# Four graph layers on eight cores: plain fp32 products in the GAT and GCN layers, both degree scales in the GCN matrix, new orders

## The chip, the cores and the metric

The kernel runs as one program on all 8 cores of one Trainium2 chip (two dies of four cores). Each core has its own 8 graphs and its own copy of the weights, and the cores exchange nothing. The metric is the time of the slowest core in microseconds (us) on the device.

Engines: PE is TensorE's matmul stream and PEld its weight loads, DVE is VectorE, ACT is ScalarE, POOL is GpSimd, SP issues the DMAs. Every engine works through its own instructions strictly in order and waits only for semaphores.

## The reference

`x` is 64 graphs of 128 nodes with 256 features; `adj` is a 128 x 128 matrix per graph, part of it zero. Four layers follow each other; after each comes `x = layernorm(x + layer(x))`:

- **Layer 0, hypergraph convolution twice.** `h = relu(P (x W1) + b1)` with 512 features and `P = Dinv H Binv H^T`, layer norm of `h`, then `P (h W2) + b2 + x`.
- **Layer 1, GAT.** `Wh = x W`; scores `Wh a1 + (Wh a2)^T`, leaky relu, masked where `adj <= 0.5`, softmax over the source axis, `h' = attention Wh`, then elu.
- **Layer 2, GCN.** `A` is `adj != 0` with ones on its diagonal and `dinv = rsqrt(deg)`. The layer is `tanh(dinv_i * sum_j A_ij dinv_j (x W)_j + b)`.
- **Layer 3, adjacency attention.** `q`, `k`, `v` from `x`, a weight per node `w_i = q_i . (adj (k mask))_i / 16`, softmax over the nodes, and `softmax(w) * v`.

## The kernel before, in words

Each core takes its 8 graphs as four groups `g` = 0 to 3 of two graphs `q`, and all four groups are in flight at once. PSUM is one tile `ps` of 8 banks, two for each group. Every step is a small function of `g` with explicit semaphore waits. What sets the order of the work are four lists written out by hand, `PE_ORDER`, `DVE_ORDER`, `ACT_ORDER` and `POOL_ORDER`: entries such as `wh:2` (step `wh` of group 2) are issued in exactly that sequence. A step that waits holds everything behind it on its engine.

The steps of one group, in the order of its data (the engine behind the step):

- Preparation: `HT_of` (DVE, the nonzero pattern), `HTB_of` (POOL), `S_product` (PE), `S_of` (ACT), `D_rows` (PE), `PT_of` (DVE), `deg_rsqrt` (POOL, `dinv`).
- Layer 0: `px`, `h` (PE), `r_of`, `r_high`, `r_sq` (ACT), `y`, `ss` (PE), `h_mean2`, `h_var`, `h_rstd`, `y_of`, `py` (PE), `v0` (DVE, with the norm's statistics), `scale0` (POOL, the norm's factors), `norm0` (one graph on DVE, one on ACT).
- Layer 1: `x1T` (PE, transposes), `x1_high` (ACT) and `x1_low` (DVE), `wh` (PE), `wh_cols` (ACT), `wh1_rows` (PE), `score_of` (ACT), `leaky` (DVE), `e_exp` (ACT), `e_rec` (DVE), `wh_scaled` (ACT), `hp` (PE), `h_neg`, `h_exp` (ACT), `v1` (DVE), `v1_sum` (POOL), `v1_stat` (DVE), `scale1` (POOL), `norm1`.
- Layer 2: `nx` (PE, X times `ATd`), `nx_high` (ACT), `nx_low` (DVE), `agg` (PE, times the weights), `agg_b` (DVE), `tanh` (ACT), `v2_sum` (POOL), `v2_stat` (DVE), `scale2` (POOL), `norm2`.
- Layer 3: `x3T`, `x3_high`, `x3_low`, `z`, `u`, `v`, `uz` (DVE), `wrow`, `w_max`, `p_exp`, `p_row`, `pcols`, `p_cols`, `v3`, `scale3`, `norm3`, and the store.

**Split products.** A product of two fp32 factors is done in three f32r matmuls. Each factor is split in a high part (a copy rounded to f32r, on ACT) and a low part (what is left, by a subtraction on DVE or POOL), and high*high, high*low and low*high are added up in PSUM (`split_product`, line 290 of the profile). `wh`, `agg`, `u` and `v` are such products of the turned activations, 2 chunks x 3 matmuls x 2 graphs for each; `h` and `y` (line 389) are too. The weights' parts are made once: `GAT_high`, `GCN_high` on ACT (lines 765, 769), `GAT_low`, `GCN_low` on POOL (958, 962). Products such as `hp` (443), `py` (403) and `z` (472) are plain fp32: one matmul instruction for each, which the profile shows as two records.

**Degrees.** `ATd_of` (ACT, line 807) scales the GCN pattern by `dinv` per partition; that is one of the two factors. The other is a scalar of the partition after `agg`, in `agg_b` (DVE, line 695), which also adds the bias row and writes to SBUF, from where `tanh` reads.

Of the kernel before, what the change touches and what calls it, by code (L numbers as in the profile page):

```python
# [7 lines left out]
    warm:0 warm:1 warm:2 Dn_cols:0 S_product:0 Dn_cols:1 warm:3 warm:4 S_product:1 D_rows:0 Dn_cols:2 D_rows:1 px:0  # L8
    px:1 D_rows:2 S_product:2 h:0 warm:5 px:2 wa_product W2_sums Dn_cols:3 h:1 D_rows:3 qk_product y:0 ss:0 S_product:3
    h:2 px:3 py:0 y:1 ss:1 h:3 py:1 x1T:0 y:2 ss:2 wh:0 x1T:1 wh1_rows:0 py:2 y:3 ss:3 wh:1 x1T:2 wh1_rows:1 py:3 hp:0  # L10
    hp:1 wh:2 x1T:3 wh1_rows:2 wh:3 nx:0 wh1_rows:3 hp:2 agg:0 nx:1 hp:3 agg:1 nx:2 x3T:0 z:0 agg:2 u:0 nx:3 z:1 wrow:0
    x3T:1 agg:3 u:1 v:0 pcols:0 wrow:1 x3T:2 v:1 z:2 pcols:1 x3T:3 u:2 z:3 u:3 wrow:2 v:2 wrow:3 pcols:2 v:3 pcols:3
"""
DVE_ORDER = """
    const mask_of:0 loops HT_of:0 HT_of:1 mask_of:1 HT_of:2 D_inv:0 HT_of:3 D_inv:1 PT_of:0 PT_of:1 mask_of:2 D_inv:2
    px_low:0 W1_low W2_sum PT_of:2 px_low:1 wa_cols W2_center r_low_front:0 D_inv:3 px_low:2 PT_of:3 h_var:0 y_of:0
    r_low_front:1 v0:0 px_low:3 h_var:1 norm0:0 y_of:1 r_low_front:2 v0:1 smask_cols r_low_front:3 x1_low:0 mask_of:3
    h_var:2 norm0:1 y_of:2 leaky:0 v0:2 e_rec:0 x1_low:1 norm0:2 h_var:3 y_of:3 leaky:1 v0:3 e_rec:1 x1_low:2 v1:0
    norm0:3 v1_stat:0 v1:1 x1_low:3 leaky:2 norm1:0 e_rec:2 v1_stat:1 nx_low:0 leaky:3 v1:2 norm1:1 agg_b:0 e_rec:3
# [5 lines left out]
    x2_of:0 S_of:0 S_of:1 px_high:0 W1_high x2_of:1 gamma_W2 S_of:2 beta_W2 px_high:1 r_of:0 px_high:2 x2_of:2 r_high:0
    r_sq:0 W2_high ATd_of:0 adjTm_of:0 GAT_high adjTm_of:1 r_of:1 r_high:1 uv_raw h_mean2:0 S_of:3 r_sq:1 adjTm_of:2
    px_high:3 r_of:2 r_sq:2 h_mean2:1 r_high:2 norm0:0 ATd_of:1 r_of:3 r_high:3 x2_of:3 x1_high:0 h_mean2:2 norm0:1
    wh_cols:0 score_of:0 r_sq:3 x1_high:1 e_exp:0 GCN_high wh_scaled:0 h_mean2:3 norm0:2 wh_cols:1 score_of:1 UV_high
    e_exp:1 x1_high:2 h_neg:0 wh_scaled:1 h_exp:0 norm0:3 wh_cols:2 h_neg:1 x1_high:3 score_of:2 ATd_of:2 h_exp:1
    norm1:0 e_exp:2 wh_scaled:2 wh_cols:3 nx_high:0 score_of:3 h_neg:2 norm1:1 h_exp:2 e_exp:3 tanh:0 nx_high:1  # L30
    wh_scaled:3 h_neg:3 norm1:2 h_exp:3 norm2:0 nx_high:2 tanh:1 x3_high:0 z_of:0 ATd_of:3 adjTm_of:3 norm1:3 tanh:2
    norm2:1 nx_high:3 x3_high:1 z_of:1 p_exp:0 tanh:3 norm2:2 x3_high:2 p_cols:0 p_exp:1 norm2:3 p_cols:1 x3_high:3
    z_of:2 norm3:0 z_of:3 p_exp:2 p_exp:3 p_cols:2 p_cols:3 norm3:1 norm3:2 norm3:3
# [10 lines left out]
def gnn_stack_kernel(nc, x, adj_t, diag_t, nodemask_t, w1_t, b1_cols, gamma_cols, beta_cols, w2_t, b2,  # L44
# [34 lines left out]
    with ctx:  # L79
# [661 lines left out]
        def _(act):  # L741
# [51 lines left out]
            def x1_high(g):
                high_part(1, g, 1)

            def nx_high(g):
                high_part(2, g, 1)
# [3 lines left out]

            def ATd_of(g):

                act.wait_ge(s_AT, done(g))
                act.wait_ge(s_dinv, done(g))
                for q in range(G):
                    last = A(ATd[:, g, q, :], AT[:, g, q, :], ACT.Copy, scale=dinv[:, g, q:q + 1])
# [286 lines left out]
```

## Time and profile before

| what | value |
|---|---|
| median of 3 runs | 118.38 us (117.74, 118.38, 124.7) |
| profiled execution | 117.13 us |
| its span, slowest of 8 cores | 115.1 us (113.6 to 115.1) |
| PE busy | 92.4 us, 80% |
| PEld busy | 84.2 us, 73% |
| DVE busy | 74.8 us, 65% |
| ACT busy | 69.3 us, 60% |
| POOL busy | 69.5 us, 60% |

The profiled execution lasted 2.0 us longer than its span, which runs from the first to the last instruction. The span of PE falls into three parts: up to 17 us the loads and the preparation, then layers 0 and 1 of the four groups overlap, then layers 2 and 3. PE has its weight loads beside its matmuls, so PEld is not a load of its own. A record of a matmul is longer than what it adds to the stream: in a dense stream the distance from start to start counts, not the length. No engine is busy all the time, so what a change is worth is read stretch by stretch.

### The profile page before, as it was taken

The numbers are of one execution on the slowest core, as the hardware profiler recorded it, in microseconds if no ns is written. First come the engines' busy times: TensorE is split into PE (matmuls) and PEld (weight loads), VectorE is DVE, ScalarE is ACT, GpSimd is POOL, SyncE is SP. The second block draws the span as 40 slices with busy tenths as digits, with TensorE's granted clock in tenths as the row PEclk, the third lists the DMA queues.
The fourth block names the chain that finished last, engine by engine and source line by source line (L and its number), as shares of the span: only waits on it lengthen the run. The fifth ranks groups of instructions, "written<-read, shape, count | busy, mean of one in ns | idle before, by whom it ended". The sixth has DMA issues, their size and how long they took to land.

```text
span 115.1 us, 2074 instructions; the slowest of 8 cores (113.6 to 115.1 us)
## 1 busy us (share of the span) xinstructions
PE 92.4 (80%) x636; PEld 84.2 (73%) x636; DVE 74.8 (65%) x255; ACT 69.3 (60%) x167; POOL 69.5 (60%) x120
## 2 busy tenths in 40 slices
...
GB/s 57 173 278 245 203 153 335 118 0 0 0 0 0 9 0 3 0 0 6 0 0 0 0 0 0 3 0 0 0 6 0 0 3 0 6 0 83 101 93 91
DMA packets 5339, 5.65 MB, mean 49 GB/s; under 512 B 1104, under 2 KB 4432, under 8 KB 5200
## 3 DMA queue, kind: packets, MB, share of 16 engines
...
q8 instruction: 5, 0.08, 0.3%
q14 instruction: 6, 0.05, 0.1%
HBM read 4.47 MB, written 1.05 MB: 48 GB/s over the span
## 4 chain that ended last, share of the span: by engine, by line
POOL 22%; PE 19%; issue 15%; DMA 10%; DVE 10%; POOLq 9%; ACT 5%; SPq 5%; DVEq 1%; ACTq 0%
DMA nmask<-in_nodemask_t 10%; PE ps L290 7%; POOLq L1005 4%; POOL rstd L1019 4%; POOL VY L1004 3%; PE ps L389 2%; DVE X L627 2%; POOL xb L999 2%; PE ps L443 2%; POOL r_lo L953 2%; DVE VY L695 2%; POOL VY L1006 2%; PE ps L453 2%; POOL hrstd L1012 2%; POOLq L1018 2%
## 5 line engine op out<-in xcount | busy, mean ns | idle before, releaser
L788 ACT ACTIVATE FT_hi<-ps 128x512 fp32r<-128x512 f32 x16 | 9.5, 593 | 7.6 <-PE ps L412 4.0
L908 ACT ACTIVATE X<-VY,nmr,rstd 128x256 f32<-128x256 f32 x16 | 9.6, 598 | 7.3 <-POOL nmr L1022 7.2
L617 DVE BATCH_NORM_STATS2 bn<-VY 128x6 f32<-128x256 f32 x32 | 12.0, 416 | 2.6 <-POOL VY L988 1.6
L593 DVE TENSOR_TENSOR FT_lo<-ps,FT_hi 128x512 fp32r<-128x512 f32 x16 | 10.8, 678 | 2.7 <-ACT FT_hi L788 2.6
L1019 POOL TENSOR_TENSOR rstd<-vare,neg_half 128x2 f32<-128x2 f32 x16 | 11.1, 696 | 2.3
L1017 POOL TENSOR_TENSOR vare<-mv,eps 128x2 f32<-128x2 f32 x16 | 3.6, 225 | 13.1 <-DVE mv L620 13.0
L290 PE MATMUL ps<-FT_hi,w_hi 128*128 128x256 f32 x32 | 9.3, 291 | 1.4 <-DVE w_lo L553 1.4
L389 PE MATMUL ps<-w_hi,r_hi 128*128 128x258 f32 x32 | 9.7, 302 | 0.0
L290 PE MATMUL ps<-wuv_hi,FT_hi 128*128 128x256 f32 x32 | 9.6, 301 | 0.0
L627 DVE TENSOR_SCALAR X<-VY,mv,rstd 128x256 f32<-128x256 f32 x16 | 8.0, 507 | 2.1 <-POOL rstd L1019 2.0
L999 POOL TENSOR_TENSOR xb<-xb,b_row 128x512 f32<-128x512 f32 x4 | 5.1, 1279 | 6.6 <-DMA nmask<-in_nodemask_t 6.6
L389 PE MATMUL ps<-w_lo,r_hi 128*128 128x258 f32 x32 | 9.0, 283 | 0.0
L389 PE MATMUL ps<-w_hi,r_lo 128*128 128x258 f32 x32 | 9.0, 283 | 0.0
L290 PE MATMUL ps<-wuv_hi,FT_lo 128*128 128x256 f32 x32 | 9.0, 281 | 0.0
L290 PE MATMUL ps<-FT_hi,w_lo 128*128 128x256 f32 x32 | 9.0, 281 | 0.0
L290 PE MATMUL ps<-wuv_lo,FT_hi 128*128 128x256 f32 x32 | 9.0, 281 | 0.0
L290 PE MATMUL ps<-FT_lo,w_hi 128*128 128x256 f32 x32 | 9.0, 280 | 0.0
L821 ACT ACTIVATE xb<-X 128x512 f32<-128x512 f32 x4 | 2.5, 624 | 9.3 <-DMA X<-in_x 9.3
L443 PE MATMUL ps<-VY,score 128*128 128x256 f32 x16 | 4.6, 414 | 3.7 <-ACT VY L877 3.7
L988 POOL TENSOR_TENSOR VY<-VY 128x512 f32<-128x512 f32 x4 | 5.2, 1295 | 3.7 <-ACT VY L886 2.1
L290 PEld LDWEIGHTS ps<-FT_hi,w_hi 128*128 128x128 f32 x32 | 6.0, 189 | 1.6 <-issue 1.6
L290 PE MATMUL ps<-wgat_hi,FT_hi 128*128 128x258 f32 x16 | 5.7, 357 | 1.4 <-DVE FT_lo L593 1.4
...
## 6 DMA issues: line engine op xcount, KB each, us to landing
...
```

The lines of the kernel that those rows point to most:

```text
L290: last = mm(dst, left(s, k), right(w, k), start=k == 0 and n == 0, stop=k == KD - 1 and n == len(PARTS) - 1)
L389: mm(ps[:, 2 * g + q, 0:D + 2], R[s][:, g, k, q, :], W2[w][:, k, :], start=k == 0 and n == 0, stop=k == KH - 1 and n == len(PARTS) - 1)
L443: last = mm(rows_of(g, 0)[:, q, :], score[:, g, q, :], Y[:, g, q, :], start=True, stop=True)
L593: T.tensor_tensor(FT[1][:, g, :, :, :], chunks_of(g, bank), FT[0][:, g, :, :, :].bitcast(fp32), ALU.subtract).then_inc(s_ftlo[layer], 1)
L617: T.bn_stats(bn6[:, layer, g, q, :], V[:, g, q, :])
L627: last = T.tensor_scalar(X[:, g, q, :], V[:, g, q, :], mv[:, layer, g, q, 0:1], rstd[:, layer, g, q:q + 1], ALU.subtract, ALU.mult)
L788: A(FT[0][:, g, :, :, :], chunks_of(g, bank), ACT.Copy).then_inc(s_fthi[layer], 1)
L908: A(X[:, g, G - 1, :], V[:, g, G - 1, :], ACT.Identity, scale=rstd[:, layer, g, G - 1:G], bias=nmr[:, layer, g, G - 1:G]).then_inc(s_xna[l ...
L988: P.tensor_tensor(V[:, g, :, :], V[:, g, :, :], Y[:, g, :, :], ALU.add).then_inc(s_v1, 1)
L999: P.tensor_tensor(xb[:, g, :, :], xb[:, g, :, :], b2_row[:].unsqueeze(1).to_broadcast([N, G, D]), ALU.add).then_inc(s_xb, 1)
L1005: pool.drain()
L1019: P.tensor_tensor(rstd[:, layer, g, :], vare[:, layer, g, :], neg_half[:], ALU.pow).then_inc(s_rstd[layer], 1)
```

## The change

Six edits, and the four orders:

- `wh` and `agg` become plain fp32 products (`plain_product`): 4 matmuls of 256 or 258 columns for a group in place of 12. ACT makes one fp32 copy (`x1_copy`, `nx_copy`) where it made the high part; `x1_low`, `nx_low` on DVE go, and so do the four steps that split the GAT and GCN weights.
- `d_rows`, a new PE step, spreads `dinv` along the free axis by two transposes for each group, in the same form as `D_rows`; it waits for `y_of` of its group, whose PSUM bank it uses.
- `ATd_of` moves from ACT to DVE and multiplies by both degree factors at once, one of them read from PSUM.
- `x1T` now also waits for `ATd_of` of its group, since it writes the bank that `ATd_of` reads.
- The GCN bias is added by a matmul with two rows (stationary -1, moving minus the rounded bias and minus the rest), 512 columns, at the start of each `agg`. `bias_rows` on DVE makes the rows once. The bias is loaded to 2 partitions instead of 128.
- `agg_b` goes; `tanh` reads PSUM.
- `PE_ORDER`, `DVE_ORDER`, `ACT_ORDER`, `POOL_ORDER` are new lists.

```diff
+            def plain_product(dst, left, right, added_to=None):
+                for k in range(KD):
+                    last = mm(dst, left(k), right(k), start=k == 0 and added_to is None,
+                              stop=k == KD - 1 and added_to in (None, G - 1))
+                return last
...
+            def d_rows(g):
+                pe.wait_ge(s_y, done(g))
+                pe.wait_ge(s_dinv, done(g))
+                for q in range(G):
+                    last = nc.tensor.transpose(squares_of(g, 1)[:, q, :], dinv[:, g, q:q + 1].to_broadcast([N, N]), ident[:])
+                last.then_inc(s_drow, 1)
...
             def x1T(g):
+                pe.wait_ge(s_ATd, done(g))
                 turn(1, g)
...
             def wh(g):
-                pe.wait_ge(s_ftlo[1], done(g))
-                pe.wait_ge(s_gatlo, 1)
+                pe.wait_ge(s_ft[1], done(g))
...
             def agg(g):
-                pe.wait_ge(s_ftlo[2], done(g))
-                pe.wait_ge(s_gcnlo, 1)
-                for q in range(G):
-                    last = split_product(rows_of(g, 0)[:, q, :], lambda s, k: FT[s][:, g, k, q, :],
-                                         lambda w, k: WGCN[w][:, k, :])
+                pe.wait_ge(s_bias, 1)
+                mm(rows_of(g, 0), neg_ones[:], neg_bias[:].unsqueeze(1).to_broadcast([2, G, D]), start=True, stop=False)
+                pe.wait_ge(s_ft[2], done(g))
+                pe.wait_ge(l_gcn, 16 * 2)
+                for q in range(G):
+                    last = plain_product(rows_of(g, 0)[:, q, :], lambda k: FTP[:, g, k, q, :], lambda k: raw_gcn[:, k, :], q)
                 last.then_inc(s_agg, 1)
...
+            def ATd_of(g):
+                dve.wait_ge(s_AT, done(g))
+                dve.wait_ge(s_drow, done(g))
+                for q in range(G):
+                    last = T.scalar_tensor_tensor(ATd[:, g, q, :], AT[:, g, q, :], dinv[:, g, q:q + 1], squares_of(g, 1)[:, q, :],
+                                                  ALU.mult, ALU.mult)
+                last.then_inc(s_ATd, 1)
...
             def tanh(g):
-                act.wait_ge(s_aggb, done(g))
-                A(V[:, g, :, :], V[:, g, :, :], ACT.Tanh).then_inc(s_th, 1)
+                act.wait_ge(s_agg, done(g))
+                A(V[:, g, :, :], rows_of(g, 0), ACT.Tanh).then_inc(s_th, 1)
```

The lists of the orders say little when read as a diff, so three places are shown as instructions. The first is PE in the middle of layer 1, before the change: `x1T:2`, `wh1_rows:1`, `py:3`, then `hp:0` and `hp:1` in one piece, and only then `wh:2` (its first rows).

```order
L412 MATMUL ps<-ident,X 128x128 x4
L434 MATMUL ps<-ident,wh 128x128 x2
L403 MATMUL ps<-VY,PT 128x256 x2
L443 MATMUL ps<-VY,score 128x256 x4
L290 MATMUL ps<-wgat_hi,FT_hi 128x258
```

The same place in the change: `x1T:2`, `wh1_rows:1`, `hp:0`, `py:3`, `wh:2`, `wh1_rows:2`, `d_rows:3`, `hp:1`, `x1T:3`, `wh:3`.

```order
L431 MATMUL ps<-ident,X 128x128 x4
L454 MATMUL ps<-ident,wh 128x128 x2
L463 MATMUL ps<-VY,score 128x256 x2
L414 MATMUL ps<-VY,PT 128x256 x2
L301 MATMUL ps<-raw_gat,r 128x258 x4
L454 MATMUL ps<-ident,wh 128x128 x2
L422 MATMUL ps<-ident,dinv 128x128 x2
L463 MATMUL ps<-VY,score 128x256 x2
L431 MATMUL ps<-ident,X 128x128 x4
L301 MATMUL ps<-raw_gat,r 128x258 x4
```

`wh:2` and the rows behind it moved ahead of `hp:1`; `r` in the rows of line 301 is the buffer that now holds the turned activations.

The second place is DVE around group 3's first norm, before: `v0:3` (three rows), `e_rec:1`, `x1_low:2`, `v1:0`, `norm0:3`, `v1_stat:0`.

```order
L661 TENSOR_TENSOR VY<-xb,ps 128x512
L617 BN_STATS bn<-VY 128x6 x2
L620 BN_AGGR mv<-bn 128x2 x2
L678 RECIPROCAL erec<-esum 128x2
L593 TENSOR_TENSOR FT_lo<-ps,FT_hi 128x512
L684 SCALAR_TENSOR_TENSOR VY<-ps,X 128x512
L627 TENSOR_SCALAR X<-VY,mv,rstd 128x256
L617 BN_STATS bn<-VY 128x6 x2
L620 BN_AGGR mv<-bn 128x2 x2
```

In the change: `v0:3`, `e_rec:1`, `v1_stat:0`, `ATd_of:3`, `norm0:3`, `leaky:2`.

```order
L695 TENSOR_TENSOR VY<-xb,ps 128x512
L651 BN_STATS bn<-VY 128x6 x2
L654 BN_AGGR mv<-bn 128x2 x2
L712 RECIPROCAL erec<-esum 128x2
L651 BN_STATS bn<-VY 128x6 x2
L654 BN_AGGR mv<-bn 128x2 x2
L626 SCALAR_TENSOR_TENSOR ATd<-AT,dinv,ps 128x128 x2
L661 TENSOR_SCALAR X<-VY,mv,rstd 128x256
L703 SCALAR_TENSOR_TENSOR score<-score 128x256
```

`v1_stat:0` went from behind `norm0:3` to ahead of it, `ATd_of:3` stands between them, and the subtraction of group 2 is gone.

The third place is PE at the first product of layer 2 in the change: `nx:0`, `wh1_rows:3`, the bias product, `agg:0`, `nx:1`. Before, `hp:2` stood where the bias product now stands, and `agg:0` was 12 rows.

```order
L473 MATMUL ps<-ATd,X 128x128 x4
L454 MATMUL ps<-ident,wh 128x128 x2
L480 MATMUL ps<-neg_bias,neg_ones 128x512
L301 MATMUL ps<-raw_gcn,r 128x256 x4
L473 MATMUL ps<-ATd,X 128x128 x4
```

`hp:2` moved ahead of `nx:0`, and one instruction for the bias came in before the four of the product.

## Rows read from the trace of the kernel before

**Rows 1.** Cores: span and mean granted TensorE clock of each.

```profile
core 3: 115.1 us, clock 0.967
core 4: 114.2 us, clock 0.969
```

**Rows 2.** Windows of PE: stretch, its length, PE busy (records), PEclk, DMA, GB/s.

```profile
48.50:60.00 11.50, 10.63 (x78) 1.00 0.01 1
60.00:66.80 6.80, 4.67 (x21) 0.75 0.00 0
66.80:78.39 11.59, 7.56 (x52) 1.00 0.00 1
78.39:87.00 8.61, 7.67 (x57) 1.00 0.01 2
87.00:97.85 10.85, 10.79 (x79) 1.00 0.00 1
```

**Rows 3.** Timeline of PE: start, length, instruction, records, [idle before, releaser].

```profile
62.68 1.47 PE L443 MATMUL ps<-VY,score 128*128 128x256 f32 x4 [2.13 <-ACT VY L877]
68.80 0.38 PE L290 MATMUL ps<-wgat_hi,FT_hi 128*128 128x258 f32 x1 [1.37 <-DVE FT_lo L593]
78.39 1.10 PE L443 MATMUL ps<-VY,score 128*128 128x256 f32 x4 [1.59 <-ACT VY L877]
82.78 0.66 PE L412 MATMUL ps<-ident,X 128*128 128x128 f32 x4 [0.94 <-DVE X L627]
97.85 0.66 PE L412 MATMUL ps<-ident,X 128*128 128x128 f32 x4
```

**Rows 4.** Timeline of PE: a pair of transposes, `z:0`, two matmuls of `agg:2`.

```profile
12.04 0.41 PE L354 MATMUL ps<-ident,Dinv 128*128 128x128 f32 x2
12.29 0.51 PE L335 MATMUL ps<-adjT,HT 128*128 128x2 f32 x4
...
83.27 1.03 PE L472 MATMUL ps<-X,adjTm 128*128 128x256 f32 x4
...
84.25 0.28 PE L290 MATMUL ps<-wgcn_lo,FT_hi 128*128 128x256 f32 x1
84.37 0.28 PE L290 MATMUL ps<-wgcn_hi,FT_lo 128*128 128x256 f32 x1
```

**Rows 5.** Groups of DVE by form: count, busy us, mean ns, idle before.

```profile
L593 DVE TENSOR_TENSOR FT_lo<-ps,FT_hi 128x512 fp32r<-128x512 f32 x16 | 10.8, 678 | 2.7 <-ACT FT_hi L788 2.6
L695 DVE SCALAR_TENSOR_TENSOR VY<-ps,dinv,gcnb_row 128x256 f32<-128x256 f32 x8 | 3.4, 471 | 0.1
L672 DVE CUSTOM_DVE_ANT_0 score<-score,negb 128x128 f32<-128x128 f32 x8 | 2.0, 290 | 0.5
```

**Rows 6.** Groups of ACT by form.

```profile
L788 ACT ACTIVATE FT_hi<-ps 128x512 fp32r<-128x512 f32 x16 | 9.5, 593 | 7.6 <-PE ps L412 4.0 <-PE ps L363 3.3 <-PE ps L453 0.2
L877 ACT ACTIVATE VY<-ps,erec 128x256 f32<-128x256 f32 x8 | 3.3, 470 | 1.0 <-DVE erec L678 1.0
```

**Rows 7.** Timeline of POOL and DVE: one `norm1` on DVE beside a sum on POOL.

```profile
69.62 1.47 DVE L627 TENSOR_SCALAR X<-VY,mv,rstd 128x256 f32<-128x256 f32 x1
69.67 1.28 POOL L988 TENSOR_TENSOR VY<-VY 128x512 f32<-128x512 f32 x1 [2.13 <-ACT VY L886]
```

**Rows 8.** Timeline of PE on core 0: `hp:1` and `x1T:3`.

```profile
62.47 1.10 PE L443 MATMUL ps<-VY,score 128*128 128x256 f32 x4 [2.14 <-ACT VY L877]
64.88 0.60 PE L412 MATMUL ps<-ident,X 128*128 128x128 f32 x4
```

**Rows 9.** Timeline of PE on core 3: `x1T:3`.

```profile
66.52 0.69 PE L412 MATMUL ps<-ident,X 128*128 128x128 f32 x4
```

**Rows 10.** Timeline of PE and ACT: the first `h`, and the weight copy it waited for.

```profile
17.10 0.35 PE L290 MATMUL ps<-FT_hi,w_hi 128*128 128x256 f32 x1 [1.42 <-DVE w_lo L553]
...
14.65 1.05 ACT L746 ACTIVATE w_hi<-raw_w 128x1024 fp32r<-128x1024 f32 x1
```

**Rows 11.** Timeline of ACT: `norm0:3`.

```profile
63.61 0.60 ACT L908 ACTIVATE X<-VY,nmr,rstd 128x256 f32<-128x256 f32 x1 [0.55 <-POOL nmr L1022]
```

More of the change, by code:

```diff
@@ L7 @@
 PE_ORDER = """
[L8 to L12, printed above, removed]
+    warm:0 Dn_cols:0 warm:1 warm:2 Dn_cols:1 S_product:0 S_product:1 D_rows:0 warm:3 Dn_cols:2 D_rows:1 warm:4 px:0
@@ new lines @@
+    S_product:2 D_rows:2 px:1 warm:5 h:0 px:2 W2_sums wa_product h:1 Dn_cols:3 qk_product D_rows:3 y:0 S_product:3 ss:0
+    h:2 d_rows:0 py:0 px:3 y:1 ss:1 h:3 py:1 x1T:0 y:2 ss:2 d_rows:1 wh:0 x1T:1 wh1_rows:0 py:2 y:3 d_rows:2 ss:3 wh:1
+    x1T:2 wh1_rows:1 hp:0 py:3 wh:2 wh1_rows:2 d_rows:3 hp:1 x1T:3 wh:3 hp:2 nx:0 wh1_rows:3 agg:0 nx:1 hp:3 agg:1 nx:2
+    x3T:0 z:0 agg:2 u:0 nx:3 x3T:1 agg:3 wrow:0 u:1 z:1 pcols:0 x3T:2 v:0 wrow:1 z:2 u:2 x3T:3 v:1 pcols:1 wrow:2 z:3
+    u:3 v:2 wrow:3 pcols:2 v:3 pcols:3
@@ L13 @@
 """
 DVE_ORDER = """
[L15 to L19, printed above, removed]
@@ L20 @@
-    v1_stat:2 nx_low:1 v2_stat:0 norm1:2 v1:3 agg_b:1 norm2:0 nx_low:2 v1_stat:3 x3_low:0 v2_stat:1 agg_b:2 norm1:3
-    norm2:1 uz:0 nx_low:3 v2_stat:2 x3_low:1 w_max:0 agg_b:3 p_row:0 norm2:2 uz:1 v2_stat:3 w_max:1 x3_low:2 norm2:3
-    p_row:1 v3:0 x3_low:3 uz:2 v3:1 w_max:2 uz:3 p_row:2 w_max:3 norm3:0 norm3:1 p_row:3 v3:2 v3:3 norm3:2 norm3:3
+    const loops HT_of:0 mask_of:0 mask_of:1 D_inv:0 HT_of:1 HT_of:2 HT_of:3 D_inv:1 PT_of:0 PT_of:1 D_inv:2 px_low:0
+    W1_low PT_of:2 mask_of:2 W2_sum mask_of:3 px_low:1 W2_center r_low_front:0 wa_cols D_inv:3 bias_rows px_low:2
@@ new lines @@
+    r_low_front:1 h_var:0 y_of:0 PT_of:3 v0:0 r_low_front:2 px_low:3 h_var:1 ATd_of:0 y_of:1 norm0:0 v0:1 norm0:1
+    h_var:2 ATd_of:1 y_of:2 r_low_front:3 v0:2 leaky:0 smask_cols ATd_of:2 h_var:3 e_rec:0 norm0:2 y_of:3 leaky:1 v1:0
+    v0:3 e_rec:1 v1_stat:0 ATd_of:3 norm0:3 leaky:2 v1:1 e_rec:2 norm1:0 v1_stat:1 v1:2 leaky:3 e_rec:3 norm1:1
+    v1_stat:2 v2_stat:0 norm1:2 v1:3 norm2:0 v1_stat:3 x3_low:0 v2_stat:1 norm1:3 norm2:1 uz:0 v2_stat:2 x3_low:1
+    norm2:2 w_max:0 p_row:0 v2_stat:3 uz:1 x3_low:2 w_max:1 norm2:3 v3:0 p_row:1 uz:2 x3_low:3 w_max:2 v3:1 p_row:2
@@ L23 @@
+    uz:3 norm3:0 w_max:3 norm3:1 p_row:3 v3:2 v3:3 norm3:2 norm3:3
 """
 ACT_ORDER = """
[L25 to L33, printed above, removed]
+    S_of:0 S_of:1 W1_high px_high:0 S_of:2 beta_W2 gamma_W2 px_high:1 r_of:0 x2_of:0 r_high:0 W2_high x2_of:1 r_of:1
@@ new lines @@
+    r_sq:0 uv_raw UV_high px_high:2 r_high:1 S_of:3 h_mean2:0 r_sq:1 r_of:2 adjTm_of:0 x2_of:2 r_high:2 px_high:3
+    r_sq:2 x2_of:3 h_mean2:1 adjTm_of:1 norm0:0 r_of:3 r_high:3 x1_copy:0 h_mean2:2 r_sq:3 norm0:1 wh_cols:0 x1_copy:1
+    score_of:0 e_exp:0 h_mean2:3 norm0:2 wh_scaled:0 wh_cols:1 score_of:1 h_neg:0 x1_copy:2 h_exp:0 e_exp:1 wh_cols:2
+    wh_scaled:1 score_of:2 norm0:3 h_neg:1 h_exp:1 x1_copy:3 e_exp:2 wh_scaled:2 norm1:0 h_neg:2 wh_cols:3 nx_copy:0
+    score_of:3 h_exp:2 e_exp:3 tanh:0 norm1:1 wh_scaled:3 nx_copy:1 h_neg:3 h_exp:3 norm1:2 norm2:0 tanh:1 nx_copy:2
@@ L34 @@
+    x3_high:0 tanh:2 norm1:3 z_of:0 norm2:1 nx_copy:3 x3_high:1 tanh:3 p_exp:0 norm2:2 z_of:1 x3_high:2 adjTm_of:2
+    p_cols:0 adjTm_of:3 p_exp:1 z_of:2 norm2:3 x3_high:3 p_cols:1 p_exp:2 z_of:3 norm3:0 p_exp:3 p_cols:2 p_cols:3
+    norm3:1 norm3:2 norm3:3
 """
 POOL_ORDER = """
-    identity HTB_of:0 HTB_of:1 AT_of:0 deg_rsqrt:0 HTB_of:2 deg_rsqrt:1 HTB_of:3 xb_of:0 AT_of:1 AT_of:2 beta_sum
-    xb_of:1 deg_rsqrt:2 r_low_back:0 W2_low sq_sum:0 xb_of:2 r_low_back:1 h_rstd:0 sq_sum:1 AT_of:3 deg_rsqrt:3 GAT_low
@@ L38 @@
-    scale0:0 h_rstd:1 r_low_back:2 sq_sum:2 scale0:1 h_rstd:2 r_low_back:3 sq_sum:3 scale0:2 h_rstd:3 xb_of:3 UV_low
-    scale0:3 v1_sum:0 GCN_low scale1:0 v1_sum:1 scale1:1 v1_sum:2 v2_sum:0 scale1:2 scale2:0 v1_sum:3 v2_sum:1 scale1:3
-    scale2:1 v2_sum:2 scale2:2 v2_sum:3 scale2:3 scale3:0 scale3:1 scale3:2 scale3:3
+    deg_rsqrt:0 identity HTB_of:0 AT_of:0 HTB_of:1 deg_rsqrt:1 HTB_of:2 AT_of:1 HTB_of:3 deg_rsqrt:2 AT_of:2 beta_sum
+    xb_of:0 r_low_back:0 W2_low sq_sum:0 deg_rsqrt:3 h_rstd:0 sq_sum:1 AT_of:3 r_low_back:1 xb_of:1 scale0:0 h_rstd:1
@@ L41 @@
+    sq_sum:2 r_low_back:2 r_low_back:3 scale0:1 h_rstd:2 xb_of:2 sq_sum:3 scale0:2 h_rstd:3 xb_of:3 v1_sum:0 scale0:3
+    scale1:0 v1_sum:1 UV_low scale1:1 v1_sum:2 v2_sum:0 scale1:2 scale2:0 v1_sum:3 v2_sum:1 scale1:3 scale2:1 v2_sum:2
+    scale2:2 v2_sum:3 scale2:3 scale3:0 scale3:1 scale3:2 scale3:3
 """
@@ L97, in gnn_stack_kernel @@
         b2_row = sb("b2_row", [N, D])
-        gcnb_row = sb("gcnb_row", [N, D])
+        raw_bias = sb("raw_bias", [2, D])
+        bias_hi = sb("bias_hi", [2, D], f32r)
+        neg_bias = sb("neg_bias", [2, D], f32r)
+        neg_ones = sb("neg_ones", [2, N], f32r)
         a_sb = sb("a_sb", [N, KD, 2])
@@ L210, in gnn_stack_kernel @@
         s_Sps, s_S, s_Dinv, s_Drow, s_PT = sem("s_Sps"), sem("s_S"), sem("s_Dinv"), sem("s_Drow"), sem("s_PT")
-        s_deg, s_dinv, s_ATd, s_negb, s_adjTm = sem("s_deg"), sem("s_dinv"), sem("s_ATd"), sem("s_negb"), sem("s_adjTm")
+        s_deg, s_dinv, s_ATd, s_drow, s_negb, s_adjTm = sem("s_deg"), sem("s_dinv"), sem("s_ATd"), sem("s_drow"), sem("s_negb"), sem("s_adjTm")
+        s_ft = [sem(f"s_ft{i}") for i in range(LAYERS)]
         s_ftps = [sem(f"s_ftps{i}") for i in range(LAYERS)]
@@ L503, in pcols @@
                 mm(ps[:, 2 * g + 1, N:N + G], prow[:, g, :], ident[0:G, 0:G], start=True, stop=True).then_inc(s_pps, 1)
-            run((warm, W2_sums, wa_product, qk_product, Dn_cols, S_product, D_rows, px, h, y, ss, py, x1T, wh, wh1_rows, hp, nx, agg,
+            run((warm, W2_sums, wa_product, qk_product, Dn_cols, S_product, D_rows, px, h, y, ss, py, d_rows, x1T, wh, wh1_rows, hp, nx, agg,
                  x3T, z, u, v, wrow, pcols), PE_ORDER)
@@ L539, in wa_cols, with bias_rows @@
                 T.tensor_copy(raw_gat[:, :, D:D + 2], cols).then_inc(s_wa, 1)
+            def bias_rows():
+                dve.wait_ge(l_gcn, 16 * 2)
+                dve.wait_ge(s_ident, 1)
+                T.tensor_scalar(neg_ones[:], ones[0:2, 0:N], -1.0, None, ALU.mult)
+                T.tensor_copy(bias_hi[:], raw_bias[:])
+                dve.drain()
+                T.scalar_tensor_tensor(neg_bias[:], bias_hi[:].bitcast(fp32), ident[0:2, 1:2], raw_bias[:], ALU.mult, ALU.subtract
+                                       ).then_inc(s_bias, 1)
             def smask_cols():
@@ L733, in v3 @@
                 norm_statistics(3, g)
-            run((const, W2_sum, W2_center, wa_cols, smask_cols, loops, W1_low, HT_of, D_inv, PT_of, mask_of, px_low,
-                 r_low_front, x1_low, nx_low, x3_low, norm0, norm1, norm2, norm3, h_var, y_of, v0, leaky, e_rec, v1, v1_stat, agg_b, v2_stat, uz, w_max,
+            run((const, W2_sum, W2_center, wa_cols, bias_rows, smask_cols, loops, W1_low, HT_of, D_inv, PT_of, mask_of, ATd_of, px_low,
+                 r_low_front, x3_low, norm0, norm1, norm2, norm3, h_var, y_of, v0, leaky, e_rec, v1, v1_stat, v2_stat, uz, w_max,
                  p_row, v3), DVE_ORDER)
@@ L788, in high_part, with plain_part, x1_copy, nx_copy @@
                 A(FT[0][:, g, :, :, :], chunks_of(g, bank), ACT.Copy).then_inc(s_fthi[layer], 1)
+            def plain_part(layer, g, bank):
+                act.wait_ge(s_ftps[layer], done(g))
+                A(FTP[:, g, :, :, :], chunks_of(g, bank), ACT.Copy).then_inc(s_ft[layer], 1)
             def px_high(g):
                 high_part(0, g, 0)
[L793 to L797, printed above, removed]
+            def x1_copy(g):
+                plain_part(1, g, 1)
+            def nx_copy(g):
+                plain_part(2, g, 1)
             def x3_high(g):
                 high_part(3, g, 1)
[L802 to L807, printed above, removed]
-                last.then_inc(s_ATd, 1)
             def adjTm_of(g):
```

44 lines of the change are left out of this document (11 added, 33 removed).

## The prediction, made before the changed kernel was run

> **What bounds the kernel now.** I read the cores first, then the windows of PE, then the waits of PE in its timeline, and last the durations of what goes and comes. The cores lie close together, and the slowest, core 3, is the one whose PE lost its full clock for a while [rows 1]. The windows show where PE is short of work: from 87.00 to 97.85 it is busy for 10.79 of 10.85 us, but from 60.00 to 66.80 for 4.67 of 6.80, and from 66.80 to 78.39 for 7.56 of 11.59 [rows 2]. From 48.50 to 78.39 that is 29.89 minus 22.86 = 7.0 us without work, from there to 97.85 another 1.0 us. So PE's amount of work sets the pace up to 48.5 us and again from about 78 us, and in between, where layer 1 of the last groups runs, the chains of a single group do. The waits say the same: `hp:1` waits 2.13 us for `wh_scaled`, `wh:3` 1.37 us for the low part, `hp:3` 1.59 us for `wh_scaled` again, `x3T:0` 0.94 us for `norm2` [rows 3].
>
> In the stretch from 60.00 the granted clock is 0.75, that is, part of it at the lower level of 1.2 GHz, after the wait of 2.13 us [rows 2, 3]. Core 0 had the same wait and kept 2.4 GHz. From `hp:1` to `x1T:3` core 0 takes 64.88 - 62.47 = 2.4 us, core 3 66.52 - 62.68 = 3.8 us [rows 3, 8, 9]: the lower clock cost core 3 1.4 us.
>
> **What it costs on PE.** In `z`, two plain products of 256 columns and one split matmul go from 83.27 to 84.25; less the 0.12 us from start to start of the split ones, a plain product is 0.43 us. Three split ones are 0.36 us [rows 4]. So each of the 32 products gets 0.07 us dearer: 2.3 us, half in `wh`, half in `agg`. The Trainium skill ("FP8 and Floating Point Precision", on how the engine multiplies) says that true fp32 is four passes through the array; four times 256 columns at 2.4 GHz is an estimate of 0.43 us, which the row bears out, but three single passes would be 0.32 us by it, and the sum would be 1.1 us higher. The measured 0.12 us decides.
>
> `d_rows` is two transposes for each group. A pair is 12.29 - 12.04 = 0.25 us, four are 1.0 us [rows 4]. The bias product has no row like it (two rows, 512 columns). Nearest from below are two split matmuls, 0.24 us, from above two plain products, 0.86 us [rows 4]. It is f32r like the split ones, so I take 0.24 us, four are 1.0 us; the other end adds 2.5 us. A gain is out of the question. The Trainium skill's "TensorE: Matmul & The Clock Gate" (Back-to-back issue gap) gives 216 ns for 512 columns of one pass; by it the four would be 0.9 us. In all PE gets 4.3 us more work.
>
> **What it takes off the chains.** Behind each copy of `x1` and `nx` a subtraction of 0.68 us goes, and with `agg_b` two instructions of 0.47 us [rows 5]. A group's chain through layers 1 and 2 gets shorter by 2 x 0.68 + 0.94 = 2.3 us, and longer by 2 x 0.3 us for the plain products: net 1.7 us. DVE loses 8 x 0.68 + 8 x 0.47 = 9.2 us, most of it between 60 and 92 us. It gets `ATd_of`, eight instructions between 0.29 us (128 columns from SBUF) and 0.47 us (256 columns from PSUM) [rows 5]; I take 0.29, 2.3 us in all. `tanh` reads PSUM instead of SBUF, 0.59 us like the other copies from PSUM [rows 6]; no change. The POOL steps that go (weight splits), the smaller bias load and `bias_rows` lie beside PE's dense part: nothing on the path. If that cover were gone, `bias_rows` would be three small instructions.
>
> **The start.** The first `h` waits 1.42 us for the low part of W1, whose high part ACT makes from 14.65 on, behind the copy of `px:0` [rows 10]. The new order makes it before. That can save half a microsecond; against it stands that `deg_rsqrt:0` is now first on POOL and holds `HTB_of:0`. With `beta_sum` earlier and two `d_rows` more, I put the start of `wh:0` 0.5 us earlier, within 1 us either way.
>
> **Layer 1, from `wh:0` to `hp:3`.** On a core at 2.4 GHz throughout this takes 29.9 - 1.4 = 28.5 us now [rows 2]. Its recorded idle is 7.0 us, and since the last record before each of some nine waits overhangs by 0.17 us, the time that the issue stream stood still is 8.5 us and its work 20.0 us. The work grows by four `wh` (1.2), one `agg` (0.3), its bias (0.2) and two `d_rows` (0.5): 22.2 us. I went through the new orders with the durations of this trace, step by step, and wrote down each wait:
>
> - `wh:2` now fills the time before `hp:1`, since it needs only the copy of `x1T:2`. Of the waits there (2.13 and before it 0.5 us) 0.5 us before `wh:2`, 0.25 us before `wh1_rows:2` and 0.6 us before `hp:1` are left.
> - `x1T:3`: `norm0:3` was ready at 64.2 us [rows 11] and the transposes came at 66.52 [rows 9]. Now they come when it is ready, 0.35 us of wait.
> - `wh:3` then waits for the copy, which stands behind `h_neg:1` and `h_exp:1` on ACT: 1.2 us.
> - `nx:1` waits for `norm1:1`, which stands on DVE behind `e_rec:3` and so behind the softmax of group 3: 1.7 us. `hp:3` follows at once, as `wh_scaled:3` (2 x 0.47 us) [rows 6] runs meanwhile.
>
> These are 4.6 us of waits instead of 8.5. The segment is 22.2 + 4.6 = 26.8 us, 1.7 us less.
>
> **Layer 2 and after.** From `hp:3` to `x3T:3`, now 97.85 - 78.39 = 19.5 us [rows 3], PE has three `agg` (0.9) and three bias products (0.7) more, and gets back 0.7 of its 1.0 us of waits, since the chains are 1 us shorter. One small `pcols` moves behind. Net 0.7 us more. What stands behind `x3T:3` (`v:1` in place of `u:2`, then the same row of steps to the store) does not change: 17.3 us.
>
> **Sum.** -0.5 - 1.7 + 0.7 = -1.5 us for a core that keeps its clock. Such a core now spans 114.2 us (core 4) [rows 1], so it comes to 112.7. Core 3 would gain its 1.4 us besides. The gaps that remain are all below 2.13 us, so I take it that no core loses its clock: slowest core 112.7 us, against 115.1 of core 3. With the 2.0 us around the span the profiled execution is 114.7 us. The two lower of the three runs, 117.74 and 118.38, lie 0.9 us above the profiled execution of 117.13 on average, so the time of a set of runs should come out near 115.3 us. I write 115.0, a little below, because the walk before the correction for the overhang came out lower (rival 4).
>
> **Rivals.**
>
> 1. *PE takes it all back.* The waits of layer 1 fall by only 2 us: 0.4 us of loss in all, or no gain beyond the clock. For it: 4.3 us of certain new work against waits that are only estimated. Also `norm` on DVE can be stretched: one took 1.47 us instead of 0.4 beside a sum on POOL [rows 7], and the new orders can put more of them there. Against it: DVE is relieved of 7 us net. Time 116.5 to 118 us.
> 2. *The order holds group 3 (slower).* `ATd_of:3` and `norm0:3` now stand behind `v1_stat:0` on DVE. That waits for `v1_sum:0`, 1.3 us on POOL [rows 7], and so for `hp:0` and two ACT steps. By my count `v1_sum:0` ends 0.2 us before `v0:3`'s statistics do; every microsecond that it comes later than this delays `x1T:3` and through it `hp:3`, which already has no work to hide it. From 3 us on, with the rest as forecast and the clock lost again in the longer gap (1.4 us), the end is 112.7 + 3 + 1.4 = 117.1 us of span, 119.7 for the runs; with more delay slower than 2%.
> 3. *The bias product at its upper end,* 2.5 us dearer, half of it inside waits: 116.3 us.
> 4. *The waits nearly vanish.* With DVE free most of the 4.6 us goes too, span 110 us, 112.3 us for the runs. For it: the walk gave 62.2 us from `wh:0` to the end before I added the overhang of the records.
> 5. *A clock loss on some core as before:* forecast plus 1.4 us, 116.4 us.
>
> **How the numbers follow.** Forecast 0.40 (114 to 116), near-vanishing waits 0.15, clock loss 0.13, PE takes it back 0.17, bias product 0.05, group 3 held 0.10. 2% of 118 us is 2.4 us, about what a measurement of this kernel can tell from no change; faster means below 115.7 us. That holds for most of the forecast (0.36), all of rival 4 (0.15), a little of 5 and 1 (0.05): 0.56. Slower (above 120.4) is the far part of rival 2 and a pile-up of 1 and 3: 0.08. The range leaves out half of rival 2 and the fast end of 4: 112.0 to 118.5 us.
>
> **What would show it.** After the change: PE's plain rows of lines 301 in steps of 0.43 us, and one bias row of about 0.24 us before the next start; PE busy near 95.5 us at full clock; DVE about 68 us. PE waits in layer 1 of less than 5 us, none above 2 us; `x1T:3` soon after `norm0:3`; a dense PE from `hp:3` to `u:3`; `x3T:3` near 95.5 us. It is wrong if `v1_stat:0` waits long with `norm0:3` behind it, if the bias row takes 0.8 us, or if the waits of `hp` merely reappear at `nx:1`.

## The result and the profile after

The changed kernel is slower: it took 1.021 times the time of the kernel before, with a 95% interval of 1.015 to 1.028. Whether that is more than the 2% named in the prediction stays open. Each kernel ran four times, in turn on one chip. The changed kernel's runs were 119.44, 120.23, 120.33 and 120.42 us, median 120.28; the kernel before had 117.74, 118.38, 124.7 and 124.75 us. Runs in which the cores of a die were held back are left out of the ratio: the two long ones of the kernel before, and 119.44 and 120.42 of the changed one. The prediction was 115.0 us, with a range of 112.0 to 118.5: it was wrong, and the time lies above its range.

The profiled execution took 120.23 us. Its cores, from the view of the cores (span and mean granted TensorE clock):

```profile
core 0: 116.3 us, clock 0.963
core 1: 116.7 us, clock 0.963
core 2: 113.3 us, clock 0.979
core 3: 115.0 us, clock 0.961
core 4: 114.3 us, clock 0.960
core 5: 113.8 us, clock 0.981
core 6: 115.2 us, clock 0.962
core 7: 118.3 us, clock 0.945
```

Before, the span was 115.1 us on the slowest core [rows 1] and 113.6 on the fastest. Now the fastest is where it was and the slowest is 3.2 us later. The column of clocks already sorts the cores: 2 and 5 have the highest clock and the shortest spans, core 7 has the lowest and the longest. The page of core 7 gives the totals, and then two rows of its forty slices:

```profile
PE 99.1 (84%) x616; PEld 86.9 (74%) x616; DVE 71.2 (60%) x250; ACT 66.6 (56%) x157; POOL 67.5 (57%) x118
...
PE   4059997999999999999988599299999999999200
...
PEclk9999999999999999999999999965699999999955
```

PE's busy time is 6.7 us above the 92.4 of before, DVE's 3.6 us below its 74.8. Part of PE's growth is the lower clock and not more work: core 2 has 94.7 us of PE, core 0 of before 91.0. Each slice is 3 us long. In the middle there is one slice with a 2 in PE, near 75 us, and right behind it the granted clock falls to 6, 5, 6: PE works at the lower of its two levels, 1.2 GHz, with 9 in its own row above. PE looks full there, but it is slow.

The waits of PE on core 7 (what was waited for: total us, times, longest):

```profile
PE ps L346 <- DVE HT L590: 4.9, 1, 4.9
PE ps L473 <- DVE X L661: 2.2, 1, 2.2
PE ps L301 <- ACT r L810: 1.4, 2, 1.0
...
PE ps L294 <- DVE w_lo L584: 0.6, 1, 0.6
...
PE ps L463 <- ACT VY L891: 0.3, 1, 0.3
```

The first is the load of the adjacency at the start. Of the waits of layer 1 that stood in [rows 3], those of `hp:1` (2.13 us) and `hp:3` (1.59) on `wh_scaled` have shrunk to the 0.3 us of line 463, and `wh:3` waits 1.0 instead of 1.37 us. One has appeared that was not there: `nx:1` (line 473) waits 2.2 us for `norm1:1` (line 661). After it PE has no recorded wait until after the last `x3T`.

### The profile page after: what moved, and what is told of

Same layout as the page of the kernel before. It is cut to its first block, busy times and chain, and to the rows that moved or that the text cites. A ratio compares the mean times of both kernels' runs of the same rounds, so it can differ in the third digit from the quotient of the medians.

```text
span 118.3 us, 2022 instructions; the slowest of 8 cores (113.3 to 118.3 us)
## 1 busy us (share of the span) xinstructions
PE 99.1 (84%) x616; PEld 86.9 (74%) x616; DVE 71.2 (60%) x250; ACT 66.6 (56%) x157; POOL 67.5 (57%) x118
## 4 chain that ended last, share of the span: by engine, by line
PE 61%; issue 12%; POOL 7%; ACT 6%; DMA 4%; DVE 4%; POOLq 2%; SPq 1%; DVEq 0%
PE ps L294 11%; PE ps L301 11%; PE ps L400 10%; DMA diag<-in_diag_t 4%; PE ps L473 4%; POOL rstd L1025 4%; PE ps L463 3%; PE ps L309 3%; PE ps L374 2%; PE ps L414 2%; PE ps L346 2%; PE ps L357 2%; PE ps L431 2%; PE ps L334 2%; ACT r L810 1%
## 5 line engine op out<-in xcount | busy, mean ns | idle before, releaser
L301 PE MATMUL ps<-raw_gcn,r 128*128 128x256 f32 x32 | 9.8, 458 | 0.0
L633 DVE TENSOR_TENSOR FT_lo<-ps,FT_hi 128x512 fp32r<-128x512 f32 x8 | 5.5, 682 | 6.6 <-ACT FT_hi L805 6.6
L301 PE MATMUL ps<-raw_gat,r 128*128 128x258 f32 x32 | 7.9, 389 | 1.4 <-ACT r L810 1.4
L661 DVE TENSOR_SCALAR X<-VY,mv,rstd 128x256 f32<-128x256 f32 x16 | 6.6, 412 | 4.0 <-POOL rstd L1025 4.0
L988 POOL TENSOR_TENSOR dinv<-deg,neg_half 128x2 f32<-128x2 f32 x4 | 2.8, 698 | 10.4 <-DVE deg L603 10.4
L301 PEld LDWEIGHTS ps<-raw_gcn,r 128*128 128x128 f32 x32 | 6.8, 225 | 2.2 <-issue 0.7
L346 PEld LDWEIGHTS ps<-adjT,HT 128*128 128x128 f32 x16 | 3.7, 295 | 6.0 <-DVE HT L590 5.6
L843 ACT ACTIVATE r<-ps,b_sb 128x256 f32<-128x256 f32 x16 | 6.6, 470 | 2.4 <-PE ps L294 2.4
L301 PEld LDWEIGHTS ps<-raw_gat,r 128*128 128x128 f32 x32 | 5.8, 190 | 2.7 <-ACT r L810 2.0
```

Source lines behind the costliest of these rows:

```text
L301: last = mm(dst, left(k), right(k), start=k == 0 and added_to is None, stop=k == KD - 1 and added_to in (None, G - 1))
L346: last = mm(ps[:, 2 * g + 1, G * N + 2 * q:G * N + 2 * q + 2], HT[:, g, q, :], adjT[:, g, q, 0:N + 1:N], start=True, stop=True)
L633: T.tensor_tensor(FT[1][:, g, :, :, :], chunks_of(g, bank), FT[0][:, g, :, :, :].bitcast(fp32), ALU.subtract).then_inc(s_ftlo[layer], 1)
L661: last = T.tensor_scalar(X[:, g, q, :], V[:, g, q, :], mv[:, layer, g, q, 0:1], rstd[:, layer, g, q:q + 1], ALU.subtract, ALU.mult)
L843: A(r[:, g, m, :, :].rearrange("p q n -> p (q n)"), ps[:, 2 * g + 1 - m // 2, m % 2 * G * N:(m % 2 + 1) * G * N], ACT.Relu, bias=b1_sb[:, ...
```

## Where the time is on a core that keeps its clock

No kernel besides these two was run, so what follows rests on their two traces, one execution of each. They hold a comparison of their own, though: all eight cores run the same instructions in the same order, and some of them lost the clock and some did not. So the cost of the new order and of PE's work can be read on a core with 2.4 GHz throughout, and the cost of the clock as the distance of the other cores from that one.

Windows of PE on core 0 before, which kept its clock, cut at `x1T:0`, `x1T:2`, `x1T:3`, `hp:3` and `x3T:3` (stretch, its length, PE busy with the number of records, clock, DMA, GB/s):

```profile
44.77:57.00 12.23, 11.87 (x96) 1.00 0.00 1
57.00:64.88 7.88, 5.22 (x32) 1.00 0.00 0
64.88:76.70 11.82, 7.79 (x54) 1.00 0.00 1
76.70:96.16 19.46, 18.45 (x135) 1.00 0.00 1
```

The same stretches in the changed kernel on core 2, which also kept it:

```profile
44.12:56.77 12.65, 12.65 (x91) 1.00 0.01 2
56.77:64.11 7.34, 6.35 (x31) 1.00 0.00 0
64.11:75.63 11.52, 8.25 (x43) 1.00 0.00 1
75.63:95.81 20.18, 20.18 (x125) 1.00 0.00 1
```

In the first three stretches, from `x1T:0` to `hp:3`, the time went from 31.93 to 31.51 us: 0.4 less. Its two parts are large and opposite: PE without work went from 7.0 to 4.3 us, PE busy from 24.9 to 27.3 us. In the last stretch the idle 1.0 us is gone and the busy time is 1.7 us higher: 0.7 us longer. Together, from `x1T:0` to `x3T:3`, 51.4 us became 51.7. **The waits that the change removed and the PE work that it added cancel to 0.3 us.** The other cores that kept their clock say the same: 51.34 to 51.43 us on cores 1, 2, 4 and 6 before, 51.67 on core 5 after.

What the added work is, in PE's timeline of core 2 (start, length, instruction, records, idle before with its releaser):

```profile
69.99 0.50 PE L480 MATMUL ps<-neg_bias,neg_ones 2*128 2x512 f32 x1
70.46 1.99 PE L301 MATMUL ps<-raw_gcn,r 128*128 128x256 f32 x8
...
76.59 0.50 PE L480 MATMUL ps<-neg_bias,neg_ones 2*128 2x512 f32 x1
77.02 1.99 PE L301 MATMUL ps<-raw_gcn,r 128*128 128x256 f32 x8
78.85 1.05 PE L473 MATMUL ps<-ATd,X 128*128 128x128 f32 x8
```

From the bias row to the next start it is 0.47 and 0.43 us, and the four plain products of `agg` take 78.85 - 77.02 = 1.83 us to the next start, 0.46 each. The first bias row may hold 0.04 us of waiting, as the copy `r` that `agg:0` reads ended at 70.41 us. Two rows of contraction do not make the bias product short. Its 512 columns alone do not explain the time either, since two split products of 256 columns take 0.24 us [rows 4]. What else it pays for is not shown: no product of this form with other columns or rows was run.

The wait that is left needs the other engines. Timeline of PE, then of DVE, POOL and ACT, all on core 2:

```profile
74.67 1.13 PE L473 MATMUL ps<-ATd,X 128*128 128x128 f32 x8 [2.22 <-DVE X L661]
75.63 1.03 PE L463 MATMUL ps<-VY,score 128*128 128x256 f32 x4
```

```profile
70.96 0.43 DVE L703 SCALAR_TENSOR_TENSOR score<-score 128x256 f32<-128x256 f32 x1 [0.72 <-ACT score L876]
71.50 0.29 DVE L706 CUSTOM_DVE_ANT_0 score<-score,negb 128x128 f32<-128x128 f32 x1
...
71.71 1.35 DVE L706 CUSTOM_DVE_ANT_0 score<-score,negb 128x128 f32<-128x128 f32 x1
...
73.63 0.17 DVE L712 RECIPROCAL erec<-esum 128x2 f32<-128x2 f32 x1 [0.56 <-ACT score L883]
73.71 0.39 DVE L661 TENSOR_SCALAR X<-VY,mv,rstd 128x256 f32<-128x256 f32 x1
```

```profile
69.52 0.70 POOL L1025 TENSOR_TENSOR rstd<-vare,neg_half 128x2 f32<-128x2 f32 x1
...
71.58 1.33 POOL L994 TENSOR_TENSOR VY<-VY 128x512 f32<-128x512 f32 x1 [0.87 <-ACT VY L900]
```

```profile
73.50 0.58 ACT L904 ACTIVATE VY<-ps 128x512 f32<-128x512 f32 x1
73.98 0.59 ACT L922 ACTIVATE X<-VY,nmr,rstd 128x256 f32<-128x256 f32 x1
```

POOL had the factors of `norm1:1` (line 1025) ready at 69.52 + 0.70 = 70.2 us. `norm1:1` ran on DVE at 73.71, 3.5 us later, and on ACT at 73.98. In between DVE worked off what stands ahead of it in the list, the softmax of group 3 (`leaky:3`, `e_rec:3`), and was idle for 0.72 us just before it: room enough for the 0.39 us of the norm. One instruction there was also far longer than its like: the second row of line 706 took 1.35 us beside a sum of POOL that began 0.13 us earlier, where the first took 0.29 ([rows 5] have 0.29 as the mean of all eight before). It is so on all eight cores, with 1.35 us for the second row on each. The line's mean in the changed kernel is 423 ns. The Trainium skill ("GPSIMD Engine Reference", Specifications) lists GpSimd's SBUF interfaces as shared with VectorE, with contention for VectorE instructions that have two SBUF inputs; this row has two, `score` and `negb`, and is the long one. That the sum is what held it is argued from the overlap, not tested. Had it taken 0.29 us, the chain behind it would have come 1.06 us earlier, an estimate from this trace's own durations.

## What the clock cost

Timeline of PE on core 7, right behind the same wait:

```profile
77.02 1.17 PE L473 MATMUL ps<-ATd,X 128*128 128x128 f32 x8 [2.22 <-DVE X L661]
77.98 1.91 PE L463 MATMUL ps<-VY,score 128*128 128x256 f32 x4
79.82 0.79 PE L480 MATMUL ps<-neg_bias,neg_ones 2*128 2x512 f32 x1
80.54 3.78 PE L301 MATMUL ps<-raw_gcn,r 128*128 128x256 f32 x8
84.12 1.39 PE L473 MATMUL ps<-ATd,X 128*128 128x128 f32 x8
```

Core 2 did `hp:3` in 1.03 and `agg:1` in 1.99 us; core 7 needed 1.91 and 3.78. The windows of core 7 show the clock itself (columns as above):

```profile
66.47:78.00 11.53, 8.27 (x44) 1.00 0.00 1
78.00:88.00 10.00, 10.00 (x36) 0.66 0.01 2
88.00:101.38 13.38, 13.38 (x91) 1.00 0.00 0
```

One window of core 0, which also lost the clock at this place:

```profile
76.00:86.00 10.00, 9.45 (x42) 0.83 0.01 2
```

Until 78 us core 7 runs like core 2 (11.5 us from `x1T:3` to `hp:3` on both). The 0.66 and the 0.83 are means of full clock and half clock. Over 10 us, 0.66 is 2 x 0.34 x 10 = 6.8 us at 1.2 GHz and 0.83 is 3.4 us. Windows of 1 us give the same 3.4 us on cores 1, 3, 4 and 6: core 7 had the lower clock twice as long as the other five. From `hp:3` to `x3T:3` it takes 101.38 - 77.98 = 23.4 us where core 2 takes 20.2: **3.2 us for the clock alone**. The whole chip, from `x1T:0` to `x3T:3`:

| cores | before | after |
|---|---|---|
| kept 2.4 GHz there | 0, 1, 2, 4, 6: 51.3 to 51.4 us | 2, 5: 51.7 us |
| lost it once | 3: 52.9 us, 7: 52.5 us | 0, 1, 3, 4, 6: 53.2 to 53.3 us; 7 (longest): 54.9 us |
| lost it twice | 5: 53.5 us | none |

So 3.4 us at the lower clock cost 1.1 to 1.6 us, and the 6.8 us of core 7 cost 3.2. Before, three of eight cores lost the clock, each of them first behind the wait at `hp:1`, in a stretch that is half empty anyway. Even there core 3 paid 1.5 us. After, six of eight lost it at the wait of `nx:1`, and what comes there, `hp:3`, bias, `agg:1`, `nx:2`, is the beginning of the stretch in which PE has no gap left; five of them paid 1.5 to 1.6 us. So the 3.2 us come from the length of the stretch and not from the place. Why it was twice as long on core 7 is not shown. The slowest core now ends 3.2 us after the slowest of before, core 3, which had a loss of its own: 1.5 us of that arose before `x1T:0`, 2.0 us between `x1T:0` and `x3T:3`, and the end is 0.3 us shorter.

The second loss on core 5 before shows that a shorter wait can be enough. A timeline row of that core and a window:

```profile
75.83 2.04 PE L443 MATMUL ps<-VY,score 128*128 128x256 f32 x4 [1.60 <-ACT VY L877]
75.00:80.00 5.00, 4.17 (x19) 0.66 0.00 0
```

There `hp:3` waited 1.60 us and the clock fell some 0.2 us before the wait ended; the other seven cores had the same wait and kept 2.4 GHz behind it.

What the traces do not settle: the same wait of 2.2 us stood on all eight cores, and two kept the clock; before, core 0 had 2.14 us at `hp:1` and kept it too. That the wait is the cause is therefore only argued: on the six cores the clock fell between 0.2 us before the end of that wait and 1.0 us after it, and before it fell only at the two longest waits of layer 1. How often it falls is open too. Of the kernel before only the profiled execution shows its cores. In the changed kernel's run of 120.33 us no core has a mean clock above 0.963, three have 0.943 or 0.944, and the slowest of these spans 118.4 us, so a core like core 7 is no accident of the profiled execution.

## The start

Timeline of DVE and of POOL on core 7:

```profile
6.46 0.17 DVE L579 TENSOR_SCALAR no_loop<-diag 128x8 f32<-128x8 f32 x1 [5.14 <-DMA diag<-in_diag_t]
...
7.59 0.17 DVE L596 RECIPROCAL Binv<-Bemax 128x2 f32<-128x2 f32 x1
```

```profile
8.66 0.69 POOL L988 TENSOR_TENSOR dinv<-deg,neg_half 128x2 f32<-128x2 f32 x1 [8.23 <-DVE deg L603]
...
10.08 0.61 POOL L977 TENSOR_TENSOR HTB<-HT,Binv 128x256 f32<-128x256 f32 x1
```

`HTB_of:0` (line 977) has its operand at 7.59 + 0.17 = 7.8 us and starts at 10.08, because `deg_rsqrt:0` (line 988) and with it `identity` stand ahead of it on POOL, and `deg_rsqrt:0` waits for `deg`. That is 2.3 us in which POOL had nothing else to do for the first 0.9. `S_product:0` on PE follows at 10.74. The `loops` step (line 579) stands ahead of the first `HT_of` on DVE, as it did before, so all of it also waits for the DMA of the diagonals. At the other end of the start the wait that the reordering was to save is smaller, not gone:

```profile
17.35 0.60 ACT L805 ACTIVATE FT_hi<-ps 128x512 fp32r<-128x512 f32 x1 [3.08 <-PE ps L374]
17.98 0.69 DVE L633 TENSOR_TENSOR FT_lo<-ps,FT_hi 128x512 fp32r<-128x512 f32 x1 [1.53 <-ACT FT_hi L805]
...
18.59 1.22 DVE L584 TENSOR_TENSOR w_lo<-raw_w,w_hi 128x1024 fp32r<-128x1024 f32 x1
...
19.95 0.36 PE L294 MATMUL ps<-FT_hi,w_hi 128*128 128x256 f32 x1 [0.65 <-DVE w_lo L584]
```

ACT makes the high part of W1 early, as foreseen, but the low part (line 584) still stands behind `px_low:0` (line 633) on DVE. The wait at `h:0` went from 1.42 [rows 10] to 0.65 us, and `h:0` itself came later: on the mean of the eight cores at 18.75 us instead of 17.42, `x1T:0` at 45.28 instead of 44.83. The cores differ by more than two microseconds here (`h:0` from 17.57 to 19.95 us), and part of that is when the DMAs landed, which no order sets; how much of the 1.3 us is POOL's is open. Core 7 had the latest start and the longest loss of clock, and so set the time.

## What was not tried

No experiment stands behind these readings. Three edits could tell the causes apart; they are given with what each reading says of them, and none has a time. The gains named are estimates from the durations above.

`norm1:1` ahead of the softmax of group 3, on DVE and likewise on ACT:

```diff
-    ... v1:2 leaky:3 e_rec:3 norm1:1
+    ... v1:2 norm1:1 leaky:3 e_rec:3
```

The wait at `nx:1` should go. On a core that keeps its clock I would not expect its full 2.2 us back: `hp:3` comes next, and `wh_scaled:3` on ACT was ready only at 75.3 us on core 2, so most of the wait would turn up at `hp:3`, and perhaps 0.7 us be gained, since `wh_scaled:3` no longer stands behind the norm. `agg:1` would then have to go ahead of `hp:3` to use the time.

`HTB_of:0` ahead of `deg_rsqrt:0` on POOL at the start, as it was before:

```diff
-    deg_rsqrt:0 identity HTB_of:0 AT_of:0 HTB_of:1 deg_rsqrt:1
+    identity HTB_of:0 AT_of:0 HTB_of:1 deg_rsqrt:0 deg_rsqrt:1
```

If POOL is what the start waits for, `h:0` comes 1 to 2 us earlier; if it is the DMAs, it does not move.

Four products on ones that nobody reads, put on PE ahead of `nx:1`:

```diff
-    agg:0 nx:1 hp:3
+    agg:0 fill:0 nx:1 hp:3
```

They leave the wait for the data as it is and take only the idle time of PE away. If the idle time is what costs the clock, six cores keep it and the slowest gains 1.5 to 3 us; if not, nothing changes.

## Why the prediction was wrong, point by point

The sum forecast a span of 112.7 us, in which core 4 of before [rows 1] was the base. Core 7 has 118.3. The 5.6 us between them, stretch by stretch:

| stretch | forecast, from core 4 | core 7 | core 2 |
|---|---|---|---|
| start to `x1T:0` | 45.46 - 0.5 = 45.0 | 46.5 (+1.5) | 44.1 (-0.8) |
| `x1T:0` to `hp:3` | 31.95 - 1.7 = 30.25 | 31.5 (+1.25) | 31.5 (+1.25) |
| `hp:3` to `x3T:3` | 19.5 + 0.7 = 20.2 | 23.4 (+3.2) | 20.2 (0) |
| `x3T:3` to the end | 17.3 | 16.9 (-0.4) | 17.5 (+0.2) |
| span | 112.7 | 118.3 (+5.6) | 113.3 (+0.6) |

- **"The gaps that remain are all below 2.13 us, so I take it that no core loses its clock"**: this step failed, and it is the largest, 3.2 of 5.6 us. The longest gap was 2.22 us, not 1.7, and six cores lost the clock at it. Even with 1.7 us the step would not have been sound: [rows 2, 3, 8] show a loss and no loss after the same wait, which bounds nothing from below, and core 5 of the kernel before lost its clock at a wait of 1.60 us. The price was taken as 1.4 us, from one case [rows 8, 9]. It held for five of the six cores, which paid 1.5 to 1.6 us; core 7, with twice the time at 1.2 GHz, paid 3.2.
- **The start, -0.5 us within 1 either way**: failed. At `wh:0`, of which the prediction spoke, it was 0.7 us later on the mean of the cores; at `x1T:0`, where the table cuts, 0.45 us later, and 1.5 us off on the core that set the end. The prediction named `deg_rsqrt:0` ahead of `HTB_of:0` and gave it no price. It also took the early high part of W1 for the whole, though the low part still stands behind `px_low:0`.
- **Layer 1, -1.7 us**: mis-sized; it was -0.4. Of the waits, forecast to fall from 8.5 to 4.6 us: the recorded idle fell from 7.0 to 4.3, and with the prediction's 0.17 us for each of six waits that is 5.3 us. So 0.7 us of the miss are waits. With 0.17 us added to each recorded one, as the forecast has them, `nx:1` is 2.4 us against 1.7, which is all of it; `wh:3` is 1.2 against 1.2, `x1T:3` 0.33 against 0.35, and `hp:1` with 0.43 against 0.6 makes up for `wh1_rows:2` with 0.43 against 0.25. The row of 1.35 us lies on the chain to `nx:1`; the forecast had no such stretched row there. The rest, some 0.6 us, is work: the bias product at 0.47, and a third `d_rows` between `x1T:0` and `hp:3`, which the prediction had put to the start.
- **The bias product, 0.24 us**: mis-sized. It was 0.43 to 0.47 us, between the two ends that were given, 0.24 and 0.86; four are 1.8 us, not 1.0. The lower end took it for two split products of 256 columns, because it is f32r like them; that rate, 0.12 us for 256 columns [rows 4], did not hold for this form, and why is open. The Trainium skill's figure from "TensorE: Matmul & The Clock Gate" (Back-to-back issue gap), 216 ns for an isolated matmul of 512 columns at full clock, does not hold for this row either; the measurement decides.
- **Plain products, 0.07 us more each**: held. Four of `wh` in a dense stretch take 1.75 us on core 2 (48.03 to 49.78) where the twelve split ones took 1.53 (48.45 to 49.98 on core 0 before), 0.06 each.
- **Layer 2, +0.7 us**: the total held, 0.7. Its parts did not all: the three bias products were 1.3 us instead of 0.7, the waits gave back all of their 1.0 us instead of 0.7, and `agg` grew by 0.2 us instead of 0.3 each. The stretch from `x3T:3` to the end held within 0.4 us.
- **DVE loses 6.9 us net**: it lost 3.6. `ATd_of` was 2.4 us against 2.3; the long rows ate the rest in part, with line 706 at 3.2 instead of 2.0 us and `negb` (line 619) at 2.0 instead of 1.1. DVE did not bound the kernel, but one of these rows lies on the chain to `nx:1`.
- **Rival 2, the order holds group 3 at `v1_stat:0`**: did not happen. `x1T:3` waited 0.16 us.
- **Rival 1, PE takes it all back**: on a core that keeps its clock this is what came true, 0.3 us of loss between `x1T:0` and `x3T:3`, against a forecast gain of 1.0. It was not quite by the rival's own way: the waits of layer 1 fell by 3.2 us and not by 2, and the dearer bias product and `d_rows` took the rest. **Rival 5, a clock loss**, came on top, on six cores, and on the slowest of them twice as dear as priced. The two were weighed as alternatives; they came together with the late start, and no case of the prediction held that sum.
- **From the span to the time of the runs**: 114.7 and 0.9 us make 115.6, not the 115.3 of the prediction. Measured, the profiled execution was 1.9 us longer than its span, and the median of the runs lay 0.05 us above it. This term is small beside the 5.6 us.
- The sign named under what would make it wrong, that "the waits of `hp` merely reappear at `nx:1`", is what the trace shows.
